# Attention and experts joined into one block, with the last head in four output banks

## What was changed

Both blocks become one, and the experts' large tensors are views of attention's that are dead by then. In the last head, step 78 is no longer split in two parts but weighed in plain float32; the head's output is projected in plain float32 (no `o_lo`) into four banks (1 and 2, former score banks, and 6 and 7), its first block before step 79 is weighed. The key sums of its second block come from 12 products with a column of ones, and the adds of step 79 are gone. VectorE takes the statistics of block 0 before the residuals of block 1 of the last head. Transposition, split, `up` of steps 0 and 1 and the logits go block by block. Six tiles of eight of the first norm are ScalarE's, four before; so is the copy of x1T; ScalarE writes the scaled hidden values of the shared steps straight into `gated`. The weight splits of steps 0 and 1 are made during the last head, by ScalarE and GpSimd; GpSimd makes `h_lo` of steps 0 to 2. The `up` of step 4 goes ahead of the gates' transposition.

```diff
+TAIL_ORDER = ((H - 2, 0, 0), (H - 2, 1, 0), (H - 2, 0, 1), (H - 1, 0, 0), (H - 1, 0, 1), (H - 2, 1, 1),
+              (H - 1, 1, 0), (H - 1, 1, 1))
...
+def is_parted(n):
+    return n % NSTEP in PARTED and n < STEPS - NSTEP
...
+NORM_ACT = (6, 6)
...
+        def key_ps(h, b):
+            return psum[:, 3 * b, :] if h == H - 1 else early_ps if b else o_ps[0]
+        def out_ps(h, b, half):
+            if h == H - 1:
+                return psum[:, 6 + half, :] if b else psum[:, 1 + half, :]
+            return early_ps if (b, half) == (0, 1) else late_ps
...
+        w1_raw = wq_raw[:, 0, :].rearrange("p (s c k) -> p s c k", s=2, c=DC)
+        w1_hi, w1_lo = (w[:, 0, :].rearrange("p (s c k) -> p s c k", s=2, c=DC) for w in (wq_hi, wq_lo))
+        w2_raw, w2_hi, w2_lo = (w[:, 1, :].rearrange("p (s d) -> p s d", s=2) for w in (wq_raw, wq_hi, wq_lo))
...
+        x1 = k_norm[:, 0:2, :].rearrange("p k (i d) -> p (k i) d", d=D)
+        x1T = k_norm[:, 2:4, :]
+        x1T_hi, x1T_lo = x_hi, x_lo
...
+        turned_ps = [[psum[:, bank, :] for bank in banks] for banks in ((0, 1), (2, 3))]
...
+            sp.wait_ge(q_projected.sem, q_projected.at(NB * nth(H - 1) + 1))
+            sp.wait_ge(wq_split.sem, wq_split.at(KVH - 1))
+            load(0, 0)
+            load(0, 1)
...
+            for step in range(2):
+                pool.wait_ge(w1_hi_done.sem, w1_hi_done.value(0, step))
+                nc.gpsimd.tensor_tensor(w1_lo[:, step], w1_raw[:, step], f32(w1_hi[:, step]),
+                                        ALU.subtract).then_inc(w1_split.sem, 1)
...
+                    for step in range(GATES):
+                        pool.wait_ge(h_hi_done.sem, h_hi_done.value(0, step))
+                        nc.gpsimd.tensor_tensor(h_lo[:, step % 2, :], gated[:, step % 2, :], f32(h_hi[:, step % 2, :]),
+                                                ALU.subtract).then_inc(h_split.sem, 1)
...
+                if h == H - 1:
+                    act.wait_ge(q_split.sem, q_split.at(NB * h + b))
+                    nc.scalar.activation(q_norm[:, b, :], o_ps[b], ACT.Copy).then_inc(o_hi_done.sem, 1)
+                    return
...
+                if h == H - 1 and i in (1, 2):
+                    w1_hi_part(i - 1)
...
+            for b in range(NB):
+                normalise(0, b, x1)
+                for d in range(DC):
+                    act.wait_ge(x1_turned.sem, x1_turned.value(0, DC * b + d))
+                    nc.scalar.activation(x1T_hi[:, d, b * QB:(b + 1) * QB], turned_ps[b][d],
+                                         ACT.Copy).then_inc(x1_hi_done.sem, 1)
+                for d in range(DC):
+                    act.wait_ge(x1_split.sem, x1_split.value(0, DC * b + d))
+                    nc.scalar.activation(x1T[:, d, b * QB:(b + 1) * QB], turned_ps[b][d],
+                                         ACT.Copy).then_inc(x1_copied.sem, 1)
...
+                if step <= GATES:
+                    if step >= 2:
+                        act.wait_ge(h_split.sem, h_split.value(0, step - 2))
+                    if step == GATES:
+                        nc.scalar.activation(gated[:, s, :], slot[s], ACT.Copy, scale=1.0 / EROWS)
+                        nc.scalar.activation(gatesT[:], slot[s], ACT.Copy).then_inc(relu_done.sem, 1)
+                    else:
+                        nc.scalar.activation(gated[:, s, :], slot[s], ACT.Relu, bias=shared_b1[:, step:step + 1],
+                                             scale=1.0 / NS).then_inc(relu_done.sem, 1)
+                    return
...
+            def x1_lo(b, d):
+                cols = slice(b * QB, (b + 1) * QB)
+                dve.wait_ge(x1_hi_done.sem, x1_hi_done.value(0, DC * b + d))
+                nc.vector.tensor_tensor(x1T_lo[:, d, cols], turned_ps[b][d], f32(x1T_hi[:, d, cols]),
+                                        ALU.subtract).then_inc(x1_split.sem, 1)
+            residual(H - 2, 0, 1)
+            add(STEPS - 2)
+            residual(H - 1, 0, 0)
+            residual(H - 1, 0, 1)
+            dve.wait_ge(res_added.sem, res_added.at(out_event(H - 1, 0, 1)))
+            statistics(0, 0)
+            residual(H - 2, 1, 1)
+            dve.wait_ge(keys_turned.sem, keys_turned.at(NB * H - 1))
+            nc.vector.reciprocal(inv_sum[:, (H - 1) % 2, HALF:NT],
+                                 key_ps(H - 1, 1)[:, 0:HALF]).then_inc(inv_done.sem, 1)
+            for half in range(2):
+                residual(H - 1, 1, half)
+            dve.wait_ge(res_added.sem, res_added.at(out_event(H - 1, 1, 1)))
+            statistics(0, 1)
+            for d in range(DC):
+                x1_lo(0, d)
+            normalise(0, x1)
+            for d in range(DC):
+                x1_lo(1, d)
...
+            def sum_last_keys(out):
+                pe.wait_ge(added.sem, added.at(last_add(STEPS - 2)))
+                for i in range(HALF):
+                    parts = [prob_sum[:, (H - 1) % 2, 1, i * P:(i + 1) * P]]
+                    for _, _, col, w in HEAD_STEPS[-1]:
+                        at = i * P - (QB - w)
+                        if at >= 0:
+                            parts.append(prob[:, (STEPS - 1) % 3, col + at:col + at + P])
+                    mm = accumulate(out[:, i:i + 1], [(part, ones[:]) for part in parts])
+                mm.then_inc(keys_turned.sem, 1)
...
+                if h == H - 1:
+                    pe.wait_ge(o_hi_done.sem, o_hi_done.at(NB * h + b))
+                    for k in range(2):
+                        mm = accumulate(out[:, k * D:(k + 1) * D], (
+                            (q_norm[:, b, (2 * half + k) * P:(2 * half + k + 1) * P], wo_raw[:, G - 1, :]),))
+                    mm.then_inc(out_projected.sem, 1)
+                    return
...
+                if n == STEPS - 2:
+                    pe.wait_ge(tanh_done.sem, tanh_done.at(n))
+                    turn_sums(h, 0, key_ps(h, 0))
...
+                if n == STEPS - 1:
+                    pe.wait_ge(tanh_done.sem, tanh_done.at(n))
+                    for half in range(2):
+                        project_out(h, 0, half, out_ps(h, 0, half))
...
+            sum_last_keys(key_ps(H - 1, 1))
+            for half in range(2):
+                pe.wait_ge(res_added.sem, res_added.at(out_event(H - 2, half, 1)))
+                project_out(H - 1, 1, half, out_ps(H - 1, 1, half))
...
+            def route(b):
+                if b == 0:
+                    pe.wait_ge(small_in.sem, small_in.value(0, 3))
+                pe.wait_ge(x1_copied.sem, x1_copied.value(0, DC * b + DC - 1))
+                for i in range(b * HALF, (b + 1) * HALF):
+                    for c in range(DC):
+                        mm = nc.tensor.matmul(logits_ps[:, i, :], x1T[:, c, i * P:(i + 1) * P], router[:, c, :],
+                                              start=c == 0, stop=c == DC - 1)
+                return mm
...
+            turn_x1(0)
+            pe.wait_ge(x1_split.sem, x1_split.value(0, DC - 1))
+            pe.wait_ge(w1_split.sem, w1_split.value(0, 0))
+            up_half(0, 0)
+            pe.wait_ge(res_added.sem, res_added.at(out_event(H - 1, 1, 0)))
+            pe.wait_ge(w1_split.sem, w1_split.value(0, 1))
+            up_half(1, 0)
+            route(0)
+            turn_x1(1)
+            pe.wait_ge(x1_split.sem, x1_split.value(0, 2 * DC - 1))
+            up_half(0, 1).then_inc(upped.sem, 1)
+            pe.wait_ge(res_added.sem, res_added.at(out_event(H - 1, 1, 1)))
+            up_half(1, 1).then_inc(upped.sem, 1)
+            route(1).then_inc(logits_done.sem, 1)
+            up(0, 2)
+            pe.wait_ge(routed.sem, routed.value(0, 0))
+            down(0, 0)
+            down(0, 1)
+            up(0, GATES + 1)
+            up(0, GATES)
+            down(0, 2)
+            up(0, GATES + 2)
+            down(0, GATES)
```

More of the change, by code:

```diff
@@ L67, in out_event @@
 def out_event(h, b, half):
+    if h >= H - 2:
+        return len(OUT_ORDER) * (H - 2) + TAIL_ORDER.index((h, b, half))
     return len(OUT_ORDER) * h + OUT_ORDER.index((b, half))
@@ L88, in last_add, with w1_tile, upped_event, gate_event @@
     return sum(ADD_COUNTS[:n + 1]) - 1
+NSTEPS = NSHARED + 1 + NROUTED
+GATES = NSHARED
+FIRST, LAST = GATES + 3, NSTEPS - 2
+ROUNDS = (LAST - FIRST) // 2
+NORM_ACT = (6, 6)
+assert FIRST % 2 == 0 and (LAST - FIRST) % 2 == 0
+def w1_tile(step):
+    assert step != GATES
+    return step - 1 if step > GATES else step
+def upped_event(step):
+    return {GATES: GATES + 1, GATES + 1: GATES}.get(step, step)
+def gate_event(step):
+    return step - (GATES + 1)
+def w1_load(step):
+    return sum(1 for x in range(step % 2, step, 2) if x != GATES)
 class Signal:
@@ new lines, in layer @@
+        var_eps = sb("ln_var_eps", [P, 2, NT])
+        rstd = sb("rstd", [P, 2, NT])
+        minus_mean, norm_shift = sb("minus_mean", [P, 2, NT]), sb("norm_shift", [P, 2, NT])
+        x1 = k_norm[:, 0:2, :].rearrange("p k (i d) -> p (k i) d", d=D)
+        x1T = k_norm[:, 2:4, :]
```

(130 more changed lines are left out.)

646 lines of the change are left out of this document (224 added, 422 removed).

## The computation

```python
# attention: 16 heads of 128, 4 key/value heads; q and k are RMS-normed and scaled by gamma
attn = einsum('bhtd,bhsd->bhts', q, k) * SCALE
attn = CAP * tanh(attn / CAP)                     # CAP = 50, then the causal mask
out  = softmax(attn) @ v ; x = layernorm(x + out @ wo.T)
# experts: 2 shared and 32 routed, hidden width 176
shared = mean over 2 of relu(x @ w1 + b1) @ w2 + b2
probs  = softmax(x @ router_w + router_b)          # top 6 of 32, weights made to sum to 1
routed = sum over 32 of gate * (relu(x @ w1 + b1) @ w2 + b2)
x = layernorm(x + shared + routed)
```

## Baseline

| what | value |
| --- | --- |
| time, median of 3 runs | 714.14 us (713.89 to 714.5) |
| the profiled execution's own time, and its span | 714.2 us, 711.7 us |
| TensorE busy | 680.0 us (96%) |
| VectorE busy | 509.5 us (72%) |
| ScalarE busy | 370.4 us (52%) |
| mean granted TensorE clock | 0.984 |
| last weighing step of attention begins (TensorE) | 403.52 us |
| one `project_out` (two tiles, three passes) at full clock | 0.72 us (407.54 to 408.26) |
| last `project_out` ends | 415.1 us |
| router logits, 32 matmuls | 428.80 to 432.5 us |
| expert loop begins (step 6) | 458.74 us |

### Its profile

One profiled execution on the slowest core, in us unless ns is written; L12 is line 12 of the kernel. 1 busy time (PEld: TensorE's weight loads), 2 busy tenths in 40 slices (PEclk: granted clock), 3 DMA queues, 4 the chain that ended last, 5 costly groups with the idle time before them and its releaser, 6 DMA issues. The chain is left out here.

```text
span 711.7 us, 9943 instructions
## 1 busy us (share of the span) xinstructions
PE 680.0 (96%) x3284; PEld 532.6 (75%) x3284; DVE 509.5 (72%) x1030; ACT 370.4 (52%) x459; POOL 44.7 (6%) x40
## 2 busy tenths in 40 slices
PE   6997999999999999999999869999999999999994
PEld 2555788778887788877887657788888888888873
DVE  0635788888888888888878878666666666666666
ACT  3555768666686666766666323343333433333332
POOL 0201000000000000000000012000000000000001
PEclk9999999999999999999999969999999999999998
DMA  6001000000000000000000010211111111111101
GB/s 236 1 0 60 0 3 29 1 30 1 0 31 1 30 1 1 1 1 1 1 1 0 1 42 23 59 45 44 44 44 52 52 44 44 44 45 56 46 22 59
DMA packets 18514, 21.36 MB, mean 30 GB/s; under 512 B 2480, under 2 KB 16688, under 8 KB 18480
## 3 DMA queue, kind: packets, MB, share of 16 engines
q1 hardware_dynamic: 18480, 20.92, 9.6%
HBM read 19.87 MB, written 1.05 MB: 29 GB/s over the span
## 5 line engine op out<-in xcount | busy, mean ns | idle before, releaser
L1086 ACT ACTIVATE hidden<-psum_moe,b 128x1024 f32<-128x1024 f32 x47 | 52.5, 1117 | 161.5 <-PE psum_moe L1324 161.5
L1185 DVE TENSOR_TENSOR h_lo<-gated,h_hi 128x1024 fp32r<-128x1024 f32 x45 | 55.2, 1226 | 85.4 <-ACT h_hi L1094 85.4
L306 ACT ACTIVATE capped<-psum_attn 128x1024 f32<-128x1024 f32 (+1 forms) x80 | 75.2, 940 | 70.9 <-PE psum_attn L647 70.9
L647 PE MATMUL psum_attn<-prob,v_all 128*128 128x512 f32 (+3 forms) x320 | 107.1, 465 | 0.0
L326 ACT ACTIVATE prob<-capped 128x1024 f32<-128x1024 f32 (+1 forms) x80 | 77.3, 967 | 0.8 <-DVE capped L472 0.6
L1338 PE MATMUL psum_moe<-h_hi,w_hi 128*128 128x512 f32 x188 | 75.0, 399 | 0.9 <-DVE h_lo L1185 0.6
L1324 PE MATMUL psum_moe<-x1T_hi,w_hi 128*128 128x512 f32 x188 | 75.5, 402 | 0.2 <-DVE w_lo L1156 0.2
L1324 PE MATMUL psum_moe<-x1T_hi,w_lo 128*128 128x512 f32 x188 | 75.5, 401 | 0.0
L1324 PE MATMUL psum_moe<-x1T_lo,w_hi 128*128 128x512 f32 x188 | 75.1, 400 | 0.0
L1338 PE MATMUL psum_moe<-h_lo,w_hi 128*128 128x512 f32 x188 | 74.1, 394 | 0.0
L1338 PE MATMUL psum_moe<-h_hi,w_lo 128*128 128x512 f32 x188 | 73.8, 392 | 0.0
(11 more groups left out here) (138 smaller groups left out, 1273.4 us busy)
## 6 DMA issues: line engine op xcount, KB each, us to landing
w_raw<-in_w SPq DMA_DIRECT2D x95, 128.0 KB, 2.1
wq_raw<-in_wq SPq DMA_DIRECT2D x4, 512.0 KB, 3.3
wo_raw<-in_wo SPq DMA_DIRECT2D x4, 512.0 KB, 3.3
capped<-in_wkv SPq DMA_DIRECT2D x2, 512.0 KB, 5.3
prob_sum<-in_xT SPq DMA_DIRECT2D x2, 512.0 KB, 5.9
res<-in_x SPq DMA_DIRECT2D x1, 1024.0 KB, 9.9
out_x<-result SPq DMA_DIRECT2D x2, 512.0 KB, 3.0
router<-in_router SPq DMA_DIRECT2D x1, 32.0 KB, 2.0
```

The costliest lines, as they stand in the source:

```text
L306: nc.scalar.activation(capped[:, n % 3, 0:w], score_ps[n % 2][:, 0:w], ACT.Tanh, scale=SCALE / CAP).then_inc(tanh_done.sem, 1)
L647: mm = nc.tensor.matmul(out, stationary, moving, start=first and j == 0, stop=final and j == len(passes) - 1, skip_group_check=True)
L1086: nc.scalar.activation(hidden[:, s, :], slot[s], ACT.Relu, bias=bias).then_inc(relu_done.sem, 1)
L1185: nc.vector.tensor_tensor(h_lo[:, s, :], gated[:, s, :], f32(h_hi[:, s, :]), ALU.subtract).then_inc(h_split.sem, 1)
```

## Timing with the edit

Run time went down by 1.2%.

The kernel after takes 703.84 us (median of 6 runs, 703.03 to 709.65), the kernel before, on the same chips, 714.01 us (6 runs, 712.73 to 714.5). The ratio is 0.9877, with a 95% interval from 0.9843 to 0.991: faster by 1.2%.

What follows compares the result with a forecast made beforehand. The prediction took TensorE-VectorE hand-overs as the bound: 5.6 us of waits plus 2.5 us of clock less 2 us of added work, 6.1 us, with a little from GpSimd and ScalarE 7 us, so 707.1 us (range 702.5 to 711.0).

Steps and rivals of the forecast that it cites:

- the waits for the output bank, for the adds and for the first norm: TensorE's transition waits of 2.1, 1.8 and 5.2 us, 9.1 us in all; 5.6 us of idle time to be saved.
- The gates' chain: In the transition, it was to stay near TensorE's pace, about neutral.
- half of the half-clock loss back: TensorE work at granted clock 0.50 would be some 4.3 us shorter at full clock; about half back, 2.5 us, was expected.
- 2 us of added TensorE work: Plain float32: four projections about 1 us more, step 78 0.5 us; key-sum products for transpositions some 0.5 us more.
- extra banks: More output banks, with key sums needing no adds, were to remove the 1.8 and 2.1 us waits nearly whole.
- TensorE is full on both sides of the transition: Before and after the transition TensorE has no idle time, so what is saved there reaches the end.
- GpSimd's and ScalarE's share: Their part of the early expert steps was to add a little, taking the gain from 6.1 to 7 us.
- The way to a slower kernel: VectorE holds TensorE in short gaps, half clock from 405 to 440 us; ends near 717 us; chance of slower 0.05.

## Review

### Why the prediction was right, and where it was wrong

**The main cause.** The kernel got 10.2 us faster (714.01 to 703.84 us) mainly because VectorE takes the first query block's layer-norm statistics ahead of the second block's residuals, so that the first block's norm and transpositions run while the second block is still being finished. With that one order put back, and all the rest of the change in place, the kernel took 710.47 us, 6.6 us more in the median. Every one of those five runs took 708.11 us or more, and four of the six runs of the kernel after 704.17 us or less. The direction is clear, the size less so: at about the same mean clock the difference is some 3.5 us, and two other forms of the kernel after, which kept this order, had medians of 706.3 us (the key sums by adds again) and 706.5 us (the last head in two output banks again). A further 2.8 us lie in the unchanged expert loop and the end. The rest of the change has what remains, 0.8 us by the medians and up to 3.9 us if the order is worth only the 3.5 us, the higher clock of most executions among it.

**How the time goes when the order is put back.** TensorE waited 5.1 us for the first norm again, and its waits summed to 9.3 us against 6.2 us. From the last weighing step to the first `up` pass the profiled execution took 17.9 us (404.96 to 422.82), the kernel after 11.2 us (405.65 to 416.81). Of these 6.7 us, 4.9 are the hand-over: the wait of 5.1 us, 1.7 us more for the transpositions (2.7 as against 1.0), 1.9 us less for the low part that follows. The other 1.8 us lie ahead of that wait, where the clock fell at about 410 us. It fell at the same place in the form with two banks, which has no such wait, so this part is not the wait's doing. Behind the wait the first twelve `up` passes took only 0.4 us more than in the kernel after (4.87 as against 4.45 us). The spans say the same within their scatter: four of 708.1 to 709.7 us at 0.985, 709.0 us in the mean, against 704.6 us at 0.984 for the kernel after and 706.4 us at 0.984 for its form with two banks, some 3.5 us. With the order put back no run was above 0.990, with it four of six are at 0.992 or 0.994; whether the order makes a high clock likelier, so few runs do not show.

**Why this kernel's time scatters.** The runs of the kernel after show this:

| mean clock | 0.994 | 0.994 | 0.994 | 0.992 | 0.984 | 0.981 |
| --- | --- | --- | --- | --- | --- | --- |
| span, us | 701.1 | 701.7 | 701.7 | 702.3 | 704.6 | 707.8 |

The kernel before stayed between 0.979 and 0.986. The transition after the change leaves waits of 3.3 and 1.6 us, and how long the clock is down around them differs from run to run: in the trace at 0.994 for some 3 us, behind the longer wait; in one at 0.981, of the form with two banks, in stretches between 412 and 435 us. With the waits of the two traces equal, that made 5.7 us from the last weighing step to the `up` of step 5.

**Right: the waits for the output bank, for the adds and for the first norm go.** The prediction took 9.1 us of waits, kept 3.5 us of them (2 us for the first block's low part, 1.5 us for the second's) and so saved 5.6 us. The three waits of 9.1 us are gone, but new ones of 5.7 us stand there, which leaves 3.4 us saved: 3.3 and 1.6 us for the low parts, and 0.8 us for a residual that frees a bank in the last head. The first was put too low by 1.3 us, though the prediction had named what makes it, the second block's statistics ahead of the first low part; the second was right. The gates' chain stayed near TensorE's pace as said, with one wait of 0.4 us.

**Too small: half of the half-clock loss back, 2.5 us.** Summed over the windows from 405 to 440 us, busy time times the missing share of the clock, the loss was 6.7 us before (4.03 x 0.50 + 4.57 x 0.50, and 2.4 us in the five other windows) and 1.1 us after (3.19 x 0.34). That is 5.6 us back in the profiled execution, counted as TensorE's busy time and not as time on the chain: in the kernel before, idle products that held the clock up to 428 us gave 1.9 us. In the profiled execution the logits, now made by blocks, did not pull the clock down.

**Too small: 2 us of added TensorE work.** The prediction gave the last head's four plain projections 1 us, the step weighed in plain float32 0.5 us and the key-sum products 0.5 us. The projections grew by 0.6 us (1.72 us a pair as against 1.44 us) and the step by 0.2 us, but the 12 products with ones take 2.6 us where four transpositions took about 0.4 us: 3 us in all. The products bought nothing either: they took the 1.8 us wait for the adds away and put 2.2 us of work there, and with the adds restored the best span was 701.5 us as against 701.1 us.

**Wrong reason: extra banks.** The prediction said that extra banks would take away the 2.1 us wait for the output bank. With the last head back in two banks the waits were the same line by line, and the best span was 700.5 us. So the banks were not what took the wait away. What did was not isolated: in the kernel after the last head's first block is projected before the last weighing step, and the order of the residuals is changed too.

**Left out: the pace of the expert loop.** The prediction said that TensorE is full on both sides of the transition, so that what is saved there reaches the end, and put the loop at nothing. TensorE was full, but its pace changed. Twelve `up` passes in the loop went from 2.81 to 2.73 us, most of it because x1T's parts came to lie elsewhere, as views of attention's tensors. With only these parts moved to another tensor, the passes took 2.79 us and the loop 2.1 us more; the rest, from 2.79 to 2.81 us, was not isolated. The loop is worth 2.8 us from the loop's start to the end and is most of the 3.3 us between the predicted 707.1 us and the measured 703.84 us; the other errors, 3.4 us of waits saved for 5.6, 5.6 us of clock for 2.5, 3 us of work for 2, cancel (a sum of 6.0 us for 6.1), and that is luck. Ahead of the loop 7.2 us were gained, so 1.2 us are in none of these terms; the prediction had 0.9 us there for GpSimd's and ScalarE's share, which no run tests. The time fell inside the range of 702.5 to 711.0 us.

**The way to a slower kernel.** The prediction feared that VectorE would hold TensorE in many short gaps, that the clock would stay at half from 405 to 440 us, and that the kernel would end near 717 us. The low clock is real, but not the gaps: in the one execution at 0.981 that was seen in full, of the form with two banks, the clock was down in stretches from 412 to 435 us while the waits were those of the execution at 0.994. The slowest execution of the kernel after had a span of 707.8 us, 6.7 us above the best, and not the 13 us that it would take to reach 717 us.

### What to carry to other kernels

When a stage needs the whole of its input for no good reason, look first at the order within the engine that hands over. Here moving four statistics ahead of three residuals was worth 3.5 to 6.6 us, once the norm and the transpositions went block by block; two more banks and cheaper key sums showed no gain of their own. A half-clock stretch behind a wait is to be counted only where TensorE's own work sets the chain: filling the waits with idle products gave back 1.9 us. See where the clock fell before blaming the wait: in two of the executions seen it fell ahead of the longest one. And when tensors move, compare the time of one unchanged group in a full loop before crediting the gain to the edit.

### What the runs showed of the hardware

The pace of a float32r pass of 512 columns depends on where its operands lie. Passes of the same shape, with TensorE busy throughout, come every 0.2275 us (2.73 / 12), 0.230 us, 0.2325 us or 0.234 us, and moving the moving operand alone from one tensor to another changed 0.2275 to 0.2325 us. The Trainium skill, page "TensorE: Matmul & The Clock Gate", section "Wait — 56ns, not 53.3ns?", has 426.7 ns from start to start for 512 columns at 1.2 GHz and 215.7 ns at 2.4 GHz. At half clock this trace agrees, at full clock its passes take 12 to 18 ns more, and for this kernel the measured pace counts; the timeline of the kernel after shows both levels (start, duration, line, operands):

```profile
417.83 0.63 PE L1114 MATMUL psum_attn<-x_lo,wq_hi 128*128 128x512 f32 x1
418.25 0.63 PE L1114 MATMUL psum_attn<-x_hi,wq_hi 128*128 128x512 f32 x1
...
420.39 0.39 PE L1114 MATMUL psum_attn<-x_hi,wq_hi 128*128 128x512 f32 x1
420.62 0.40 PE L1114 MATMUL psum_attn<-x_hi,wq_lo 128*128 128x512 f32 x1
```

Starts are 0.42 us apart in the first pair and 0.23 us in the second. The Trainium skill, page "SBUF — State Buffer", section "Who interferes with whom", says that only the port pair shared by VectorE and GpSimd brings contention; no run here shows whether the 5 ns come from contention or from something else.

Plain float32 products with a one-column moving operand are dear for what they do: 24 passes took 2.6 us, 0.11 us each. Their 128x128 stationary operand changes with every product, but no run shows that this sets the price.

An unchanged order of work gave different clock histories from one execution to the next, 0.981 to 0.994 for the kernel after. In the form with two banks, at 0.981, the clock fell at about 412 us, and with the order of the statistics put back, at 0.985, at about 410 us, both times while TensorE was busy with the one-column products and the projections; in the trace of the kernel after at 0.994 it fell only behind the 3.3 us wait. What decides between them wasn't isolated.
